# A decoder layer on one core: ScalarE squares the projected keys and queries, with the element step moved from the write to the read

### What is the reference?

```python
def _rmsnorm(x, gamma):
    inv = rsqrt(mean(x * x, axis=-1) + EPS)      # over the 16 elements of a head
    return x * inv * gamma

q = (x @ Wq).reshape(B, L, H, hd).transpose(0, 2, 1, 3)
kv = (ctx @ Wkv).reshape(B, Lc, 2, H, hd).transpose(2, 0, 3, 1, 4)
k, v = kv[0], kv[1]
q, k = _rmsnorm(q, q_gamma), _rmsnorm(k, k_gamma)
attn = softmax(einsum('bhld,bhmd->bhlm', q, k) / sqrt(hd))
out = einsum('bhlm,bhmd->bhld', attn, v)
x = layernorm(x + out.reshape(B, L, D) @ Wproj)
```

### What does the change do?

Which side of the square has the step.

Before, ScalarE visits a tile in the order (c, d, h): it reads 512 elements in order and writes them with a step of 16 elements. After, it visits in the order (c, h, d): it reads with a step of eight elements and writes in order. The values, the layouts, the waits and the order of the steps stay.

```diff
-                    act.activation(squares[n][:, :, :].rearrange("p t (c h d) -> p (t c) d h", c=DC, d=HD),
-                                   src.rearrange("p t (c d h) -> p (t c) d h", c=DC, d=HD), ACT.Square)\
+                    act.activation(squares[n][:, :, :].rearrange("p t (c h d) -> p (t c) h d", c=DC, d=HD),
+                                   src.rearrange("p t (c d h) -> p (t c) h d", c=DC, d=HD), ACT.Square)\
                         .then_inc(signal[n + "_sq"], 1)
```

### Where does the old version spend its time?

The page is one execution under the profiler, slowest core; times in us unless marked ns, Lnnn a source line. Parts: engine busy times, 40 slices in busy tenths (PEclk is TensorE's granted clock), DMA queues, the critical chain, the costliest instruction groups (busy, mean ns, idle before and its releaser), DMA issues. The chain is left out here.

```text
span 721.5 us, 15836 instructions
## 1 busy us (share of the span) xinstructions
PE 654.3 (91%) x5488; PEld 447.3 (62%) x5488; DVE 547.3 (76%) x1160; ACT 428.9 (59%) x849; POOL 331.3 (46%) x306
## 2 busy tenths in 40 slices
PE   5788899999999999999999999999999999977683
PEld 4354566676767576676767675767766666634341
DVE  2463886979798888989797988889888978674623
ACT  2326476757667485757577675857576757644140
POOL 3207481817373553728082735537282818362001
PEclk9698999999999999999999999999999999997675
DMA  4323233332413233242424132322423231303000
GB/s 138 97 66 99 78 91 90 89 90 52 135 51 94 74 91 86 75 119 75 119 56 137 46 104 68 91 81 80 115 75 105 75 104 31 104 2 103 16 1 29
DMA packets 64511, 58.31 MB, mean 81 GB/s; under 512 B 9136, under 2 KB 64176, under 8 KB 64432
## 3 DMA queue, kind: packets, MB, share of 16 engines
q1 hardware_dynamic: 64432, 57.31, 28.2%
HBM read 14.81 MB, written 4.19 MB: 26 GB/s over the span
## 5 line engine op out<-in xcount | busy, mean ns | idle before, releaser
L854 DVE TENSOR_REDUCE peakX<-work 128x2 f32<-128x512 f32 x256 | 158.7, 681 | 6.3 <-PE work L446 5.0
L719 ACT ACTIVATE ptX<-score 128x512 f32<-128x512 f32 x256 | 135.7, 608 | 33.7 <-PE score L488 32.7
L842 DVE TENSOR_REDUCE peakS<-work 128x2 f32<-128x512 f32 (+3 forms) x176 | 105.6, 635 | 25.7 <-PE work L432 25.6
L711 ACT ACTIVATE ptS<-score 128x512 f32<-128x512 f32 x192 | 105.0, 619 | 7.0 <-PE score L471 6.9
L1077 POOL TENSOR_SCALAR_AFFINE_SELECT ptS<-ptS 128x512 f32<-128x512 f32 (+1 forms) x96 | 87.1, 920 | 35.3 <-ACT ptS L711 34.1
L446 PE MATMUL work<-kaX,qaX 96*128 96x256 bf16 x512 | 89.5, 278 | 9.1 <-DVE peakX L854 4.2
L488 PE MATMUL score<-qaX,kaX 98*128 98x256 bf16 x512 | 86.0, 283 | 7.4 <-DMA qaX<-negX 6.5
L1099 POOL COPY vaX<-kvraw 128x256 f32<-128x256 f32 x32 | 12.9, 431 | 172.8 <-PE out_bank L528 172.8
L1091 POOL TENSOR_TENSOR q_rsq<-q_msq,halfpow 128x32 f32<-128x32 f32 x16 | 87.0, 5436 | 2.6 <-POOL q_msq L1086 0.4
L1091 POOL TENSOR_TENSOR k_rsq<-k_msq,halfpow 128x32 f32<-128x32 f32 x16 | 86.9, 5433 | 2.3
L446 PEld LDWEIGHTS work<-kaX,qaX 96*128 96x128 bf16 x512 | 43.7, 99 | 56.9 <-DVE peakX L854 21.1
(11 more groups left out here) (115 smaller groups left out, 1218.6 us busy)
## 6 DMA issues: line engine op xcount, KB each, us to landing
qaS<-partS SPq DMA_DIRECT2D x96, 128.0 KB, 2.4
kaX<-k_parts SPq DMA_DIRECT2D x96, 128.0 KB, 2.4
qaX<-q_parts SPq DMA_DIRECT2D x96, 128.0 KB, 2.4
xT<-in_xT SPq DMA_DIRECT2D x16, 256.0 KB, 3.1
ctxT<-in_ctxT SPq DMA_DIRECT2D x16, 256.0 KB, 3.1
x_res<-in_x SPq DMA_DIRECT2D x16, 256.0 KB, 3.1
out<-x SPq DMA_DIRECT2D x16, 256.0 KB, 2.2
wkvx<-in_wkv SPq DMA_DIRECT2D x1, 512.0 KB, 5.6
```

Of the source, the lines that this page charges most:

```text
L711: act.activation(dst, score_of(b, "S", c)[:, :], ACT.Exp, scale=SCALE)\
L719: act.activation(ptX[:, kt, h:h + 2, :].rearrange("p h q -> p (h q)"), score_of(b, "X", c)[:, :], ACT.Exp, scale=SCALE).then_inc(signal["e ...
L842: dve.tensor_reduce(peak["S"][:, 0:HC * BLOCKS].rearrange("p (x i) -> p i x", i=BLOCKS)[:, i, x:x + n], w[:, 0:n * keys].rearrange("p (j k ...
L854: dve.tensor_reduce(top[:, t, h:h + 2], w[:, :].rearrange("p (h k) -> p h k", h=2), AX.X, ALU.max).then_inc(w.drained, 1)
```

### What were the times without the change?

| | before |
|---|---|
| median of 3 runs | 725.98 us |
| the profiled execution | 723.18 us, span 721.5 us |
| mean granted TensorE clock | 0.954 |
| PE (matmul) busy | 654.3 us, 91% |
| DVE (VectorE) busy | 547.3 us, 76% |
| ACT (ScalarE) busy | 428.9 us, 59% |
| POOL (GpSimd) busy | 331.3 us, 46% |
| squares on ScalarE, keys and queries | 18.2 and 17.0 us, 16 instructions each |

### What happened to the run time?

The edit hardly moved the run time (+0.35%).

After the change the kernel takes 728.53 us, the median of 19 runs (724.94 to 733.25), against 725.73 us for the kernel before, the median of 19 runs beside them (722.17 to 728.79). The ratio is 1.0035 with a 95% interval of 1.0018 to 1.0051: slower by 2.5 us, between 1.3 and 3.7. The differences in microseconds given here follow this ratio; it is not the quotient of the two medians, which is 1.0039, or 2.8 us.

The account below looks back on a forecast made before the run. TensorE, busy 91% of the span, was taken to bound the kernel. Weighing a stepped read as dear as the write (nothing moves) against a free one (2 to 5 us gained) gave about 1 us of gain: 725 us, between 720.5 and 728.5.

Parts of the forecast that it names:

- a gain of about 1 us: Whole kernel: centre after weighing a read costing the same as the write against a free read, giving 725 us.
- the stated range: Whole kernel: 720.5 to 728.5 us; chances 0.23 faster by over 0.5%, 0.64 within 0.5%, 0.13 slower by over 0.5%.
- The price of the step: ScalarE's two squares per batch: the write step costs about 0.54 and 0.47 us; a stepped read likeliest costs about the same.
- equal, free, or half a microsecond dearer: ScalarE's stepped read: equal, nothing moves; free, 2 to 5 us gained; dearer by 0.5 us per square, about 729 us.
- The slack of TensorE: From VectorE to TensorE: little of a change in the squares arrives; at most 11.7 us of waits could come back.
- two others: TensorE's waits besides the maxima: 1.0 us for exponentials behind the key square, 6.5 us in four waits for stacked maxima.
- squares without a step would give 2 to 5 us: Whole kernel, if the stepped read were free: a gain of 2 to 5 us, out of at most 11.7 us.
- the 16 us that leave ScalarE: ScalarE's squares over 16 batches: 16 x (0.54 + 0.47) us would leave ScalarE if the read were free.
- the three listed waits of TensorE: TensorE: 4.2 us for maxima behind the key sum, 1.0 for exponentials, 6.5 for stacked maxima; at most 11.7 us back.

### Why was the prediction wrong?

The prediction leaned to a gain of about 1 us, and the kernel lost 2.5 us. The median of 728.53 us lies only 0.03 us above the stated range; what failed is the direction, in two steps.

**The price of the step.** The prediction said that a ScalarE read with a step would likeliest cost what the write with a step costs, so that nothing would move, and gave 725 us with a range up to 728.5. The read is dearer: 1195 against 1139 ns for the square of the keys and 1137 against 1064 ns for the queries, while a square in order on both sides took 683 and 618 ns. It was weighed as equal, free, or half a microsecond dearer; a read dearer by 0.06 or 0.07 us had no term in the sum.

The Trainium skill's page "SBUF — State Buffer", in the section "Door 1: The DMA port swizzle", says that accesses that each touch a new 16-byte line pay a penalty. Both steps here, eight and 16 elements of 4 bytes, go past such a line, and the runs agree that both pay; that the read pays more than the write is seen in these runs alone.

**The slack of TensorE: the step that failed most.** Slack is the time by which a result may come later before the engine that needs it stands still. The prediction took TensorE's waits from the matmuls alone, 4.2 us in all for VectorE's maxima and 11.7 us with two others, and concluded that little of what happens to the squares reaches TensorE: a read dearer by half a microsecond per square, 16 us over the batches, was to cost about 3 us, a fifth. At that rate the 0.13 us by which the two squares of a batch grew would cost 0.02 us, an estimate from those numbers; the batch grew by 0.10 us. But the sum of the waits doesn't tell what a later release costs: where TensorE waits already, however short the wait, a delay can pass on. How often it waits showed best at the weight loads, which run ahead of the matmuls: there the same trace had 55 waits for the same maxima, 21.1 us in all, though the matmuls themselves stood still during only 5.2 us of that. In a steady batch VectorE worked for nearly 10 us from the key sum on without a wait of 0.15 us or more, so a delay of the sum goes through nearly whole: the weight load that needs the first maximum behind the sum waited 0.37 us before and 0.42 us after.

**The main cause.** The squares got longer, and the batch got longer with them: from the start of one key square to the next it took 39.52 us before, 39.62 after. With the keys' square alone turned round it took 39.58 us (0.06 for 0.058 us of square); with the queries' alone, 39.56 us (0.04 for 0.072 us, through VectorE's remainder of the keys, whose wait at TensorE's weight loads went from 0.3 to 2.7 us). The two add up to the 0.10 us. With the stepped read kept but 32 of 512 elements left out, so that the squares were as long as before, undisturbed batches took 39.52 us and the kernel as long as before (ratio 0.9993, 0.9971 to 1.0015). So it is the length of the squares, not the disturbance of other engines by the pattern. If all 16 batches lose as much, this is 1.6 us of the 2.5 us measured (1.3 to 3.7).

**What of the size stays open.** The changed kernel run once more on another chip was only 0.7 us slower (ratio 1.0009, 0.9991 to 1.0027). Both intervals hold 1.6 us, and neither alone fixes it. In that run GpSimd's three masks for the self-attention took 3.06 us in each steady batch instead of 2.90, the longer query square cost next to nothing, and the batch took 0.08 us more than one with masks like that and squares of the old length, or an estimated 1.3 us in 16 batches; that the kernel before ran in the same way there is inferred, not seen.

The clock may hold the rest. On one chip the kernel before took a median of 728.07 us in the 9 executions with a mean granted clock of 0.949 or less, and 724.09 us in the 22 others. So a median moves with the share of such executions, by more than the whole change. With the change it was 14 of 19; the clocks of the 19 runs of the kernel before beside them are not known. On the other chip such executions were as common without the change (17 of 23) as with it (7 of 12). In the first pair of profiles 1.2 us more were lost where the granted clock fell to 0.5 of full speed (1.2 GHz) before the end of the last query projection; but profiles with that early fall took 88.0 to 91.0 us from the last key square to the end and those without it 89.5 to 90.0, so no lasting cost of it is shown.

**What held, in part by luck.** That squares without a step would give 2 to 5 us, and not the 16 us that leave ScalarE, was about right: squares in order on both sides, in a kernel that leaves out the regrouping by head, gave 5.2 us (2.7 to 7.8). The reason given, that no more than the three listed waits of TensorE could come back, was not what happened: of their 11.7 us, 9.8 were still there. A batch took 39.22 us, 0.30 us less for 0.90 us of shorter squares. In that run the masks took 3.04 us, and masks of 3.06 us came with a batch that was 0.15 us longer where the squares were long; so about 0.45 us came back for equal masks, an estimate, and why the other half of the 0.90 us didn't reach the period is not shown.

### What carries over to other kernels?

Ask of an engine that bounds the kernel not only how long it waits but how often: every place with a wait, however short, can pass a delay on. Weight loads show such places that the matmuls' waits leave out; their waiting time is not lost time and must not be added up as a price. Where batches repeat, compare the period of one undisturbed batch between two traces: it resolved 0.04 us here, while the total times could not resolve 1 us. And a slope measured for a small delay holds for small delays only: 0.13 us more cost 0.10 us per batch, 0.90 us less gave back 0.30, or about 0.45 against batches with masks in the same form.

### What did the runs show of the hardware?

VectorE's product of two tiles in SBUF and GpSimd's masks hold each other up, and which of them gives way changes the batch. In one run with the same instructions in every steady batch, the product took 1.16 us and the three masks 2.90 us in some batches, and 0.68 and 3.06 us in others; the batch took 39.52 and 39.67 us. With the product at 1.16 us the middle mask took 0.68 us and the last 1.62; with the product at 0.68 us the middle one took 1.27 and the last 1.18. The same product of the queries, beside none of these masks, took 0.68 us. The longer VectorE instruction went with the shorter batch, since TensorE waits for the masks (0.26 us behind the longer ones). What decides between the two is not shown: in both, the product began 0.7 us after the first mask. The Trainium skill's page "GPSIMD Engine Reference", section "Specifications", says that GpSimd shares its SBUF interfaces with VectorE, with contention when VectorE has two SBUF inputs; these 0.48 and 0.16 us agree with it.

The step of a ScalarE instruction adds nearly as much as the whole instruction takes without it: 618 ns for a square of 512 elements in order on both sides, 1064 ns with a write step of 64 bytes, 1137 ns with a read step of 32 bytes.
